# Row maxima moved from buffer to stack in one step, in a two-layer cross-attention kernel

**Trace summary.** How to read it: one execution, slowest core, us unless ns; L and a number is a source line. 1 busy time by engine, 2 the same in 40 slices (tenths; PEclk the granted TensorE clock), 3 DMA queues, 4 the chain that set the end, 5 groups by cost and what they waited for, 6 DMA issues and landing times.

```text
span 1467.1 us, 16794 instructions
## 1 busy us (share of the span) xinstructions
PE 1356.3 (92%) x5600; PEld 521.5 (36%) x5600; DVE 909.6 (62%) x1062; ACT 918.5 (63%) x1298; POOL 166.6 (11%) x124
## 2 busy tenths in 40 slices
PE   3899799999989999999999999999999999989965
PEld 1333233433334343333334333333433333333332
DVE  4765565666656666766666666666666666666332
ACT  2266477575656757666676756667575666757742
POOL 5102011110101101010111101011010101000000
PEclk8799899999999999999999999999999999999986
DMA  8544546464563645445464644647454464722120
GB/s 212 146 111 136 111 138 142 121 132 125 141 120 128 154 134 127 130 137 123 142 153 124 134 119 133 128 133 155 128 129 128 132 129 118 151 86 78 50 82 15
DMA packets 111382, 183.83 MB, mean 125 GB/s; under 512 B 19488, under 2 KB 24624, under 8 KB 111168
## 3 DMA queue, kind: packets, MB, share of 16 engines
q1 hardware_dynamic: 82880, 131.36, 37.7%
q10 hardware_dynamic: 28416, 51.39, 11.9%
HBM read 121.84 MB, written 60.85 MB: 125 GB/s over the span
## 4 chain that ended last, share of the span: by engine, by line
PE 78%; DMA 11%; ACT 5%; DVE 3%; issue 2%; SPq 1%; POOL 0%; ACTq 0%; DVEq 0%; POOLq 0%
PE att L566 30%; PE spare L452 10%; PE ring L539 10%; PE spare L473 9%; PE ring L553 9%; DMA shift<-neg_max 6%; PE spare L479 5%; PE ring L490 2%; DMA q_stack<-shift 2%; PE spare L515 2%; ACT probs L615 1%; DVE row_max L906 1%; ACT probs L732 1%; DMA inv_dram<-dens 1%; SPq L302 1%
## 5 line engine op out<-in xcount | busy, mean ns | idle before, releaser
L906 DVE TENSOR_REDUCE row_max<-ring 128x2 f32<-128x1024 f32 x512 | 611.4, 1221 | 302.5 <-PE ring L553 298.7
L615 ACT ACTIVATE probs<-ring 128x1024 f32<-128x1024 f32 x512 | 505.9, 1022 | 141.2 <-PE ring L539 140.6
L566 PE MATMUL att<-probs,values 128*33 128x512 f32 x2048 | 514.8, 613 | 0.4
L539 PE MATMUL ring<-q_stack,k_stack 51*128 51x512 f32 x1024 | 229.9, 447 | 44.2 <-DMA q_stack<-shift 38.6
L553 PE MATMUL ring<-k_stack,q_stack 49*128 49x512 f32 x1024 | 231.8, 450 | 19.0 <-DMA q_stack<-parts_q 11.3
L566 PEld LDWEIGHTS att<-probs,values 128*33 128x33 f32 x2048 | 92.8, 110 | 233.4 <-issue 226.7
L539 PEld LDWEIGHTS ring<-q_stack,k_stack 51*128 51x128 f32 x1024 | 97.6, 187 | 171.1 <-DVE row_max L906 79.1
L553 PEld LDWEIGHTS ring<-k_stack,q_stack 49*128 49x128 f32 x1024 | 99.3, 190 | 126.7 <-issue 84.4
L479 PE MATMUL spare<-probs2T,values 128*128 128x512 f32 x256 | 127.7, 624 | 4.0 <-issue 2.3
L806 POOL TENSOR_TENSOR split_k<-split_k 128x512 fp32r<-128x512 f32 x32 | 40.7, 1273 | 659.4 <-ACT split_k L700 659.4
L691 ACT ACTIVATE raw<-att 128x512 f32<-128x512 f32 x128 | 77.5, 605 | 9.7 <-PE att L566 9.5
(11 more groups left out here) (78 smaller groups left out, 988.8 us busy)
## 6 DMA issues: line engine op xcount, KB each, us to landing
k_stack<-parts_k SPq DMA_DIRECT2D x192, 128.0 KB, 5.6
q_stack<-parts_q SPq DMA_DIRECT2D x192, 128.0 KB, 5.0
moments_dram<-raw SPq DMA_DIRECT2D x256, 66.0 KB
xs<-x_dram ACTq DMA_DIRECT2D x32, 512.0 KB, 4.9
parts_k<-split_k SPq DMA_DIRECT2D x32, 512.0 KB, 3.2
parts_q<-split_q SPq DMA_DIRECT2D x32, 512.0 KB, 4.4
ctx_v<-ctx_dram ACTq DMA_DIRECT2D x32, 512.0 KB, 4.2
ctx_k<-ctx_dram ACTq DMA_DIRECT2D x16, 512.0 KB, 3.6
```

What stands on the lines that cost most here:

```text
L539: last = nc.tensor.matmul(ps[:, a, :], k_stack[p][rows, h, kb * P:kb * P + P], q_stack[p][rows, h, :], start=True, stop=True)
L566: last = nc.tensor.matmul(att[STRIP * a:STRIP * a + COLS, :], values[p][:, kb, HALF * a + h, :], probs[h % 2][:, kb, a, :], start=(kb == 0 ...
L615: nc.scalar.activation(probs[h % 2][:, kb, :, :], slot("st", b, t), ACT.Exp, scale=SCALE).then_inc(exp_done.sem, 1)
L906: nc.vector.reduce_max(row_max[:, t // 16, :, t % 16], slot("mx", d, t), axis=AX.X).then_inc(max_done.sem, 2)
```

**Starting point.**

- median of 3 runs: 1478.04 us (1477.36 to 1483.51)
- profiled execution, its own time: 1468.88 us
- profiled execution, span: 1467.1 us
- TensorE matmul busy: 1356.3 us (92%)
- VectorE busy: 909.6 us (62%)
- ScalarE busy: 918.5 us (63%)
- mean granted TensorE clock: 0.955

**Task.**

```python
attn = softmax(where(kv_mask, einsum('bhqd,bhdk->bhqk', q * scale, k), -inf))
mean = einsum('bhqk,bhkd->bhqd', attn, v)
ex2  = einsum('bhqk,bhkd->bhqd', attn, v * v)
std  = sqrt(relu(ex2 - mean * mean))
x    = (masked_instance_norm(x, mask) * std + mean) * mask
```

```python
attn = softmax(einsum('bnd,bdm->bnm', q, k), axis=2)
out  = einsum('bcm,bnm->bcn', v, attn) + x
```

**Patch.** The store to DRAM is gone, with its buffers and its semaphore. `load_shift` now stands where the store stood, four blocks ahead of the first score (block 8 for the second half), and waits for `neg_max` itself. Per half it issues four transfers in place of two: each writes one row of the q stack (4 x 512 elements, 8 KB) from 16 partitions of `neg_max` (128 elements each). VectorE, before it overwrites `neg_max`, waits for the load of the other half where it waited for the store.

```diff
-    "x mask": 39, "scale 1": 46, "store k": -30, "store q": -22, "store shift 0": -4, "store shift 1": 8,
-    "load shift 0": -2, "load shift 1": 10, ...
+    "x mask": 39, "scale 1": 46, "store k": -30, "store q": -22, "load shift 0": -4, "load shift 1": 8,
...
-        shift_out = [Tally(f"shift_out{h}", 16) for h in range(2)]
-        shift_in = [Tally(f"shift_in{h}", 32) for h in range(2)]
+        shift_in = [Tally(f"shift_in{h}", 32 * PARTS) for h in range(2)]
...
-            def store_shift(d, p, half):
+            def load_shift(d, p, half):
                 sp.wait_ge(*neg2.after(d, half + 1))
-                sp.sem_inc(turns, 1)
-                sp.wait_ge(*shift_out[half].after(d, 0))
-                sp.dma_start(shift_dram[half][p].rearrange("s r i -> r s i"), neg_max[:, :, :].bitcast(fp32))\
-                    .then_inc(shift_out[half].sem, 16)
-
-            def load_shift(d, p, half):
-                sp.wait_ge(*shift_out[half].after(d, 16))
                 sp.sem_inc(turns, 1)
                 sp.wait_ge(*shift_in[half].after(d, 0))
                 for a in range(2):
-                    src = shift_dram[half][p][:, 16 * a:16 * a + 16, :]
-                    sp.dma_start(q_stack[p][STRIP * a + ROW_MAX:STRIP * a + ROWS, 4 * half:4 * half + 4, :].bitcast(fp32),
-                                 src.rearrange("s (h q) i -> s h (q i)", q=KB)).then_inc(shift_in[half].sem, 16)
+                    for s in range(PARTS):
+                        row = STRIP * a + ROW_MAX + s
+                        sp.dma_start(q_stack[p][row:row + 1, 4 * half:4 * half + 4, :].bitcast(fp32)
+                                     ,
+                                     neg_max[16 * a:16 * a + 16, s, :].bitcast(fp32))\
+                            .then_inc(shift_in[half].sem, 16)
...
-                    pe.wait_ge(*shift_in[0].after(b, 32))
+                    pe.wait_ge(*shift_in[0].after(b, 32 * PARTS))
...
-                dve.wait_ge(*shift_out[1 - half].after(d + half - 1, 16))
+                dve.wait_ge(*shift_in[1 - half].after(d + half - 1, 32 * PARTS))
```

More of the change, by code:

```diff
@@ L42 @@
     "mask x 1": 24, "invert": 25, "stats": 29, "mean": 31, "ex2": 33, "var": 34, "x scale": 37, "x shift": 37,
-    "x mask": 39, "scale 1": 46, "store k": -30, "store q": -22, "store shift 0": -4, "store shift 1": 8,
-    "load shift 0": -2, "load shift 1": 10, "gather dens": 22, "gather mean": 26, "gather ex2": 24,
-    "store inv": 26, "load inv": 29,
+    "x mask": 39, "scale 1": 46, "store k": -30, "store q": -22, "load shift 0": -4, "load shift 1": 8,
+    "gather dens": 22, "gather mean": 26, "gather ex2": 24, "store inv": 26, "load inv": 29,
 }
@@ L134, in build @@
                    for p in range(2)] for n in "qk"]
-    shift_dram = [[nc.dram_tensor(f"shift_{h}{p}", (PARTS, HALF * KB, P), fp32, kind="Internal").ap()
-                   for p in range(2)] for h in range(2)]
     moments_dram = [nc.dram_tensor(f"moments_dram{p}", (HEADS, COLS, T), fp32, kind="Internal").ap() for p in range(2)]
@@ L385, in body @@
                             load_shift(d, parity(p, when), half)
[L386 to L390, removed]
                     d = due(b, m, AT["load inv"])
@@ L533, in scores @@
                 if t == 0:
-                    pe.wait_ge(*shift_in[0].after(b, 32))
+                    pe.wait_ge(*shift_in[0].after(b, 32 * PARTS))
                 if t == 16:
-                    pe.wait_ge(*shift_in[1].after(b, 32))
+                    pe.wait_ge(*shift_in[1].after(b, 32 * PARTS))
                 for a in range(2):
```

**Forecast.** TensorE, busy for 92% of the span, was taken to bound the kernel, so only its waits and lower clock could be won back. 1478 - 26 (shorter path) - 20 (clock) = 1432 us, range 1411 to 1464.

**Effect.** New time over old: 0.9676, so faster.

The kernel with the change takes 1442.05 us (median of 4 runs, 1422.36 to 1451.14) against 1477.7 us (median of 4): 36 us or 2.4% faster. The ratio of the fast runs alone, in which the runs of 1451.14 and 1445.52 us are left out as slow, is 0.9676 (95% interval 0.957 to 0.9782).

The account below looks back on a forecast made before the run.

Parts of the forecast that it names:

- The path of the rows: From neg_max to the q stack, before a batch's first score matmul: 1.74 us shorter a batch, 26 us over 15.
- the load's leg: Load from DRAM into the q stack after the store: 2.46 us for semaphore, issue and landing, removed by the change.
- three more issues: Extra transfer issues the change adds on the way to the q stack: 0.24 us each, 0.72 us together.
- The step that failed: At a batch's first score matmul, a path 1.74 us shorter was booked as 26 us less TensorE waiting over 15 batches.
- The clock: TensorE's clock around the wait, 0.89 over 16 us: a wait under a microsecond should mostly avoid the dip, 20 us counted.
- all dips: TensorE clock lost in the 16 us around each wait: 1.8 us a batch, 26 us over 15 batches.
- The best case: Every TensorE wait for the q stack load and every clock dip gone: 1478 - 39 - 26 = 1413 us.
- The strongest way to the other side: Four scattered transfers land 2.5 us later, 15 waits grow, to about 1516 us; chance of slower 0.06.
- the two legs: Old route of the rows through DRAM: store of 5.78 us, then load of 2.46 us, in the batch followed.
- SyncE's freed queue: What SyncE no longer blocks on was claimed to be off the path; no size given.
- VectorE's new wait: VectorE's wait on the load of the other half was claimed to be met long before; no size given.
- the first score of a batch: Matmul where TensorE was said to wait once a batch for row maxima: 38.6 us, 15 waits of 2.57 on average.

**Why the prediction was right, and where a term was off.**

The forecast was 1432 us, in a range of 1411 to 1464; the change took the time from 1477.7 to 1442 us.

**Main cause.** The change takes the store and the load through DRAM off the path of the first score matmul of a batch's second half. What that is worth shows when nothing else holds that matmul: with VectorE multiplying by the inverse denominators of the batch before, so that it waits for no fresh load, TensorE's wait for these rows falls from 40.7 us without the change to 15.7 us with it, and the time from 1478 to 1428 us. The changed kernel as it is gains 36 us and not 50, because the same matmul has a second condition that ended only a little earlier: VectorE must free its PSUM slot with a row maximum, and stands, in program order, at a product that needs the inverse denominators. The wait for row maxima at that line rises from 3.1 to 33.7 us in the trace of the change. Taking that stand out is worth 13 us in the changed kernel (1428 against 1441 us, the latter with SyncE made to stand until the rows had landed, which left the time of the change as it was) and nothing in the kernel before (1478 against 1474 us). So the stand was there before, hidden; the change uncovered it.

**The path of the rows: right in sum, in part by luck.** The forecast was that dropping the load's leg, less three more issues, shortens the path by 1.74 us a batch and leaves 0.8 us of a mean wait of 2.57. From the end of `neg_max` to the last landing, the path took 9.1 us on average before (14 second halves), 7.8 us in the trace of the change and 7.0 us in a second trace with the same transfers (SyncE made to stand until they land). With the inverses out of the way the wait fell by 25 us (40.7 to 15.7) where 26 were booked. But what was left was not 0.8 us in every batch: it was 7 waits of up to 4.4 us, and they came from the queue, not from the route. With the four transfers issued ahead of the inverses, 1.3 us of it remained.

**The step that failed: the shorter path was taken to be a shorter wait.** The sum booked 26 us of waits by that path alone, and did not ask which condition of that matmul ends next. Between the two traces, TensorE's waits fell by 36.4 - 30.6 = 5.8 us; in the second trace (1441.65 us, where the wait for row maxima was 26.7 us) by 36.4 - 23.6 = 12.8 us. The trace before held the answer: in the batch that the forecast followed, the row maximum ended at 773.02 us and TensorE went on at 773.47, a gain of 0.45 us, where the 1.74 us booked are more than the whole wait of 1.65 us; over the 14 second halves it comes to 8.9 us. That the time still fell in the range is owed to its width, 53 us, as much as to the sum.

**The clock: right in kind, near in size.** 20 us were booked for a wait too short to cost clock. TensorE's busy time, for the same 5600 matmuls, fell by 12.1 us in the trace of the change and by 15.6 us (1356.3 to 1340.7) in the second trace. A batch with a wait of 0.82 us kept a clock of 1.00 in its 16 us; one of 7.78 us fell to 0.79. With both waits nearly gone (inverses of the batch before, transfers issued ahead of them), busy time was 1331.8 us, 24.5 less than before, near the 26 us that the forecast gave for all dips.

**The best case: right.** "Every wait and dip gone" was put at 1413 us. With VectorE's stand out and the four transfers issued ahead of the inverses, the kernel took 1413.8 us. This kernel uses another batch's inverses, so it shows what the waits cost and is no kernel to use.

**The strongest way to the other side: did not happen.** Four scattered transfers were feared to land 2.5 us later than the two legs. They are late at times (8.44 us in one batch), but only behind the 512 KB of inverses issued just ahead; issued in front of these, none took over 4.6 us, and the time fell by 14.5 us. The Trainium skill says in "DMA: Bandwidth & Descriptors", section "Queues, rings and completion order", that each DMA engine consumes the descriptors of a ring in order; this agrees, since order of issue alone moved the longest landing from 8.5 to 4.6 us.

**The smaller points.** That SyncE's freed queue is off the path is borne out as far as it was tried: with SyncE standing 23.5 us until the rows had landed (69.5 us at the store before), the kernel took 1441.65 us, no more. VectorE's new wait, on the load of the other half, shows up nowhere among its waits. The three more issues were mis-sized: 0.59 us each and not 0.24, so 1.88 us for the three with the gaps between them (329.74 to 331.62 in one batch's chain), where 0.72 was booked. With the transfers ahead of the inverses, TensorE waited 1.3 us for rows that had the same issues, so that did not decide. The forecast also spoke of the first score of a batch; 14 of the 15 waits were at the first score of its second half.

Left open: how the 36 us of the timed runs split between waits and clock, since the traces are of single executions (1437 and 1449 us) and the changed kernel's runs spread over 29 us; how exact the 13 us are, since the change by itself was not timed beside the kernel without VectorE's stand; and whether all of SyncE's former stand was off the path, since only a third of it was put back.

**What to carry to other kernels.**

Before booking a wait as won, look for the other conditions of the same instruction, and at when each was met in the trace: the gain is the distance to the second-latest, here 0.45 us of a wait of 1.65 in the batch that was followed. An engine that idles in program order at something unrelated, at no cost so far, is the first suspect once a longer wait is gone. Where a small urgent transfer follows large ones in a queue, its place in the queue can be worth as much as its route: 14.5 us here, for issuing the large ones one block later.

**What the runs showed of the hardware.**

Issuing one row of the q stack from 16 partitions of `neg_max` (8 KB) occupied SyncE for 0.59 us (median of 128), while the store of all of `neg_max` to DRAM (32 KB) took 0.31 and each load of two rows from DRAM (16 KB) 0.25 us; a transfer with fewer bytes cost twice the issue time. No run shows why.

```profile
L309 SPq DMA_DIRECT2D q_stack<-neg_max x128: 542/589/1652, 60.8 to 1345.5; - x128
```

```profile
L310 SPq DMA_DIRECT2D shift<-neg_max x32: 302/306/345, 59.4 to 1361.1; - x32
L319 SPq DMA_DIRECT2D q_stack<-shift x64: 223/246/259, 60.9 to 1363.6; - x64
```

A wait of 1.65 us was followed by a granted clock of 0.89 over its 16 us in the kernel before: four `att` matmuls took 1.85 us behind it, where four took 0.98 us a little later, so they ran at the lower of the two levels, 1.2 and not 2.4 GHz. A wait of 0.82 us brought no dip. The Trainium skill's "TensorE: Matmul & The Clock Gate", section "What's actually happening", has the rate follow how busy TensorE was just before; the two batches agree. The length of one wait does not settle it, though: in the trace with SyncE made to stand, TensorE was busy for 13.91 of 16 us around a wait of 2.1 us and kept a clock of 1.00 (last fence below).

```profile
774.24 1.85 PE att L566 x4
...
779.60 0.98 PE att L566 x4
```

```profile
332.00:348.00 16.00, 13.91 (x64) 6.22 (x64) 11.33 (x13) 8.12 (x10) 0.00 (x0) 1.00 0.34 78
```
